# A four-layer attention kernel: the 16-head attention's first four heads get their stacked queries by halves of the tokens

## The chip, the cores and the metric

The kernel runs on one core of a Trainium2 chip. The metric is the device time of one execution in microseconds; of several runs the median is taken. The core has a matmul engine (PE, whose weight loads are listed as PEld), a vector engine (DVE), an engine for activations and copies (ACT), a general one (POOL) and a queue that only issues transfers (SP). Each runs its own instruction list in order; semaphores tie the lists together.

## The reference, cut to what matters

Four layers, each an attention and a feed-forward block with a residual. The change lies in the attention of the last layer: 2 sequences of 256 tokens (512 tokens in all), width 128, 16 heads of 8 columns, 512 keys per sequence.

```python
def _L3_xattn_ref(x, y, Wq, bq, Wkv, bkv, Wo, bo):
    N_HEADS = 16
    ...
    q = (jnp.einsum('bld,ed->ble', x, Wq) + bq).reshape(b, l, h, dh)
    kv = (jnp.einsum('bmc,ec->bme', y, Wkv) + bkv).reshape(b, m, h, 2 * dh)
    k, v = (kv[..., :dh], kv[..., dh:])
    scale = 1.0 / jnp.sqrt(jnp.asarray(dh, x.dtype))
    att = jax.nn.softmax(jnp.einsum('blhd,bmhd->blmh', q, k) * scale, axis=2)
    out = jnp.einsum('blmh,bmhd->blhd', att, v).reshape(b, l, d)
    return jnp.einsum('bld,ed->ble', out, Wo) + bo
...
x = x + _L3_xattn_ref(_layernorm(x, axis=-1), ctx_768, ...)
```

## The kernel before

The whole program is one list per engine, written out by hand; nothing reorders it, so what an engine does next is what the code says next. Tokens lie in four tiles of 128 (`T = 4`); a half is two tiles, which is one of the two sequences (`K5 = 256` tokens). The blocks are numbered 0 to 7, and the names of the 16-head attention, block 6, end in 6 or begin with `l6_`.

**Precision by stacking.** Queries and keys are split in three bf16 parts each (`q6_parts`, `k6_parts`), so that nine products of parts, stacked along the contraction axis (`R6` = 72 rows), give float32 scores in one bf16 matmul. `query6_stack` and `key6_stack` hold these rows for every head, three more rows take the negated row maximum, and 24 rows are zero.

**Where the stacked queries come from.** For heads 4 to 15 nine transfers issued by SP (line 1993, `l6_sp`) copy the parts into place, 96 KB each; they wait until the second half's parts are there, count `l6_q_stack`, and PE waits for all nine ahead of head 2's scores. For the first four heads (`F6 = 4`) PE does it instead: `l6_first_pe` multiplies the parts by 0/1 matrices (`sel6`), twelve matmuls of 512 tokens into the PSUM banks `S6_BANK` = 3, 4, 6, 7, and the banks are copied to `query6_stack`: heads 0 and 2 by ACT, 1 and 3 by DVE (`l6_first_copy`).

**The prologue in order.** The layer norm ahead of block 6 goes by halves. The first half's norm and query matmul (line 1998) lie in the last steps of block 5. After these DVE adds the second half's residual, takes its statistics, splits the first half's query (`l6_parts_dve(0)`, lines 2182 to 2188) while POOL computes the inverse deviation, and writes the second half's normalized rows (line 169). PE runs spare matmuls in between (`warm_pe`, line 188), then transposes these rows, ACT copies them to `xT` (line 206), PE multiplies by the query weights, DVE splits the second half, PE makes the stacks, ACT and DVE copy them.

**The head pipeline.** For each head, PE computes the scores of four token tiles by rows (`l6_row_scores_pe`, line 2019) into two alternating banks, DVE takes each tile's maximum (line 2149), POOL splits the four maxima in parts (`l6_parts_pool`, lines 2262 to 2265), PE turns them (`l6_turn_pe`, line 2025), and DVE copies them into the three extra rows of the stack (`l6_rows_dve`, line 2153). Only then come the scores proper, keys by queries (`l6_st_pe`, line 2034), with the maximum already subtracted; ACT takes their exponential (line 2232), and PE multiplies by the values (`l6_pv_pe`, line 2044). Maxima run two to three heads ahead. Heads 0 to 3 are written out, 4 to 11 run in a loop, 12 to 15 are written out. The transfer wait is this line in `l6_pe`:

```python
            l6_early_head_pe(pe, 1, False)
            pe.wait_ge(l6_q_stack, 16 * 9)
            l6_early_head_pe(pe, 2, True)
```

After its nine issues SP waits for them too, since the next block's weights go where the query parts lay (line 2352, then the issues of line 2346).

## Time and profile before

| | us |
|---|---|
| median of 3 runs (520.86 to 522.87) | 521.08 |
| the profiled execution | 519.56 |
| its span, first to last instruction | 517.8 |
| PE busy | 479.3 (93%) |
| DVE busy | 304.6 (59%) |
| ACT busy | 184.9 (36%) |
| POOL busy | 112.9 (22%) |

The span is 1.76 us shorter than the time of the same execution; that much lies around it. Granted TensorE clock over the span: 0.997 of full speed. All times in the rows further down are microseconds from the start of the span; block 6 begins at about 360 and the part that the diff touches ends at about 374. The "chain that ended last" of the profile is followed back from the last instruction, at each step to what released it.

### The profile page before, as it was taken

The page shows a single profiled execution, that of the slowest core. Times are in us where ns is not written, and L with a number is a line of the kernel's source. Part 1 is how long each engine was busy: PE and PEld are TensorE (multiplying, and loading weights), DVE is VectorE, ACT ScalarE, POOL GpSimd, SP SyncE. Part 2 cuts the span into 40 slices and gives each one's busy share as a digit, 9 for nine tenths or more (in the row PEclk, how much of TensorE's full clock was granted, in tenths as well). Part 3 has the DMA queues.
Part 4 walks back from the last instruction along what each step waited for, and adds up shares of the span by engine and source line. Part 5 has one row for each costly group of instructions (what it writes and reads, how often), then busy time and mean ns, then how long its engine had stood idle before and what let it go on. Part 6 is the DMA issues. An engine that isn't in the chain of part 4 may idle for free.

```text
span 517.8 us, 7809 instructions
## 1 busy us (share of the span) xinstructions
PE 479.3 (93%) x2689; PEld 312.8 (60%) x2706; DVE 304.6 (59%) x776; ACT 184.9 (36%) x359; POOL 112.9 (22%) x228
## 2 busy tenths in 40 slices
PE   7999999999999988888887899998789999889997
PEld 3666666666666545344553655687345555468996
DVE  2644546766666865786667432367776776265442
ACT  2534434434534534544422200120144445233331
POOL 2727300000000422761203380002122222110000
PEclk9999999999999999999999999999998999999999
DMA  8940000000000075000000096552350000003430
GB/s 258 357 149 1 0 2 0 1 0 2 0 2 0 1 223 138 0 1 1 0 1 0 17 312 102 66 77 39 48 144 1 0 0 1 1 2 123 123 123 20
DMA packets 24587, 30.24 MB, mean 58 GB/s; under 512 B 5179, under 2 KB 15995, under 8 KB 24299
## 3 DMA queue, kind: packets, MB, share of 16 engines
q1 hardware_dynamic: 24555, 29.82, 22.0%
q8 instruction: 19, 0.31, 0.3%
q14 instruction: 13, 0.11, 0.1%
HBM read 25.00 MB, written 0.29 MB: 49 GB/s over the span
## 4 chain that ended last, share of the span: by engine, by line
PE 80%; DVE 11%; ACT 4%; issue 3%; POOL 2%; DMA 1%; DVEq 0%; ACTq 0%; POOLq 0%
PE PS L329 11%; PE PS L303 10%; PE PS L1651 10%; PE PS L2044 6%; PE PS L317 5%; PE PS L2472 4%; PE PS L948 3%; PE PS L2034 3%; PE PS L2019 3%; PE PS L781 2%; PE PS L188 2%; DVE max L2149 2%; PE PS L1482 2%; PE PS L2484 1%; PE PS L309 1%
## 5 line engine op out<-in xcount | busy, mean ns | idle before, releaser
L298 ACT ACTIVATE room<-PS 128x512 f32<-128x512 f32 (+8 forms) x113 | 52.6, 484 | 117.4 <-PE PS L1651 29.2
L398 DVE TENSOR_REDUCE row_max<-PS 128x1 f32<-128x1024 f32 x32 | 39.2, 1224 | 38.8 <-PE PS L303 38.7
L303 PE MATMUL PS<-ctxT,room 96*128 96x512 f32 x128 | 60.2, 593 | 0.1
L1651 PE MATMUL PS<-weight_room,room 128*128 128x384 f32 (+1 forms) x256 | 58.5, 383 | 0.9 <-DVE room L1705 0.9
L329 PE MATMUL PS<-room,ctx_rows 128*96 128x256 f32 x256 | 57.9, 380 | 0.2 <-ACT room L298 0.2
L463 ACT ACTIVATE room<-PS,neg_max 128x1024 f32<-128x1024 f32 x32 | 35.6, 1113 | 58.4 <-DVE neg_max L400 58.4
L329 PEld LDWEIGHTS PS<-room,ctx_rows 128*96 128x96 f32 x256 | 41.3, 163 | 15.7 <-issue 3.5
L1651 PEld LDWEIGHTS PS<-weight_room,room 128*128 128x128 f32 x256 | 39.4, 191 | 17.6 <-DVE room L1705 1.8
L2149 DVE TENSOR_REDUCE max<-PS 128x1 f32<-128x512 f32 x64 | 40.9, 685 | 5.8 <-PE PS L2019 5.2
L2232 ACT ACTIVATE room<-PS 128x1024 f32<-128x1024 f32 x32 | 31.0, 1021 | 32.4 <-PE PS L2034 32.3
L317 PEld LDWEIGHTS PS<-ident,room 128*128 128x128 f32 x256 | 29.5, 141 | 10.4 <-ACT room L463 5.0
L404 DVE COPY room<-PS 128x512 f32<-128x512 f32 x32 | 21.9, 685 | 20.4 <-PE PS L317 20.4
L317 PE MATMUL PS<-ident,room 128*128 128x128 f32 x256 | 33.3, 273 | 0.2 <-ACT room L463 0.2
L188 PE MATMUL PS<-pick,identb 128*128 128x512 bf16 x127 | 32.9, 379 | 0.5
L303 PEld LDWEIGHTS PS<-ctxT,room 96*128 96x128 f32 x128 | 22.7, 190 | 16.5 <-issue 15.8
L2044 PE MATMUL PS<-room,value_head 128*32 128x256 f32 x256 | 31.0, 385 | 0.0
L948 PE MATMUL PS<-room,xT 128*128 128x512 f32 x64 | 29.0, 599 | 2.0 <-DVE room L1037 2.0
L182 POOL TENSOR_SCALAR rstd<-moments 128x2 f32<-128x2 f32 (+1 forms) x13 | 3.3, 253 | 113.8 <-DVE moments L162 113.8
L2019 PE MATMUL PS<-room 72*128 72x512 bf16 (+1 forms) x64 | 22.1, 391 | 3.6 <-DVE max L2149 2.9
L2044 PEld LDWEIGHTS PS<-room,value_head 128*32 128x32 f32 x256 | 13.7, 111 | 13.7 <-issue 4.1
L948 PEld LDWEIGHTS PS<-room,xT 128*128 128x128 f32 x64 | 11.7, 191 | 15.6 <-issue 9.3
L2472 PE MATMUL PS<-room,weight_room 128*128 128x160 f32 x128 | 19.4, 305 | 1.3 <-ACT room L298 1.3
(365 smaller groups left out, 750.7 us busy)
## 6 DMA issues: line engine op xcount, KB each, us to landing
weight_room<-in_L_ffn_W SPq DMA_DIRECT2D x24, 256.0 KB, 3.1
room<-comb_dram SPq DMA_DIRECT2D x10, 256.0 KB, 5.0
room<-room SPq DMA_DIRECT2D x9, 256.0 KB
room<-in_L_W_b SPq DMA_DIRECT2D x1, 2048.0 KB, 10.5
room<-in_L_W_first SPq DMA_DIRECT2D x1, 2048.0 KB, 16.0
wide<-comb_dram SPq DMA_DIRECT2D x4, 256.0 KB, 6.7
room<-weight_room SPq DMA_DIRECT2D x9, 96.0 KB
room<-comb5T SPq DMA_DIRECT2D x1, 768.0 KB
```

What stands on the lines that cost most here:

```text
L188: nc.tensor.matmul(bank(b), identb[:], pick5[:, 0:4, :], start=True, stop=True)
L298: return nc.scalar.activation(dst, src, ACT.Copy)
L303: ins = nc.tensor.matmul(bank(2 * (t % 2) + half), T_head[:, t * P:(t + 1) * P], ctxT[:, half * 512:(half + 1) * 512], start=True, stop=True)
L317: ins = nc.tensor.transpose(bank(4 + half)[:, q * P:(q + 1) * P], probs[:, t % 2, k * P:(k + 1) * P], ident[:])
L329: ins = nc.tensor.matmul(bank(6)[0:C, cols], ctx_rows[:, k, :], probsT[:, k, cols], start=(k == 0), stop=(k == MT - 1))
L398: link(nc.vector.tensor_reduce(row_max[:, t:t + 1], PS[:, 2 * (t % 2):2 * (t % 2) + 2, :], mybir.AxisListType.XY, ALU.max))
L948: nc.tensor.matmul(bank(i % 4), xT[:, t * P:(t + 1) * P], w1T[:, e, :], start=True, stop=True).then_inc(l3_hidden, 1)
L1651: ins = nc.tensor.matmul(bank(2 * half + q)[:, 0:width], scaled[:, n % 2, k * K5 + q * P:k * K5 + (q + 1) * P], w[:, e, :], start=(e == 0) ...
L2019: nc.tensor.matmul(bank(t % 2), query6_stack[0:R6, at(h), t * P:(t + 1) * P], key6_stack[0:R6, at(h), b * KB:(b + 1) * KB], start=True, st ...
L2044: ins = nc.tensor.matmul(bank(7)[rows, 0:K5], value_head[:, side, 4 * b + k, :], probs6[:, side, b, k * K5:(k + 1) * K5], start=(k == 0), ...
L2149: nc.vector.tensor_reduce(max6[:, side, t:t + 1], bank(t % 2), X, ALU.max).then_inc(l6_max, 1)
L2472: ins = nc.tensor.matmul(bank(2 * p + half)[:, c * CAP7:(c + 1) * CAP7], w[slot][:, chunk:chunk + P], x7T, start=True, stop=True)
```

## The change

Three things are altered in the prologue, and the rest of the kernel stands as it was.

First, the stacks of heads 0 to 3 are made by halves: `l6_first_pe(pe, half)` issues twelve matmuls of 256 tokens. The first half's run ahead of the second half's transposes, in place of six of the twelve spare matmuls; the second half's run in the middle of the row scores. Second, ACT makes all copies, eight of 256 tokens, one of them ahead of its copy of the second half's `xT`; DVE makes none. Third, the maxima of heads 0 and 1 are taken in the order of the table `FIRST6`: tiles 0 and 1 of both heads, then tiles 2 and 3, and the first two of them come ahead of the split of the second half's query on DVE. POOL starts head 0's parts after the sixth maximum rather than the fourth, as that is when head 0 is complete.

```diff
-        def l6_first_pe(pe):
+        def l6_first_pe(pe, half):
+            cols = slice(half * K5, (half + 1) * K5)
             pe.wait_ge(l6_value, MT + 2)
+            if half == 1:
+                pe.wait_ge(l6_first_copied, F6)
             for a in range(3):
-                pe.wait_ge(l6_q_parts, 3 + a + 1)
+                pe.wait_ge(l6_q_parts, 3 * half + a + 1)
                 for h in range(F6):
-                    ins = nc.tensor.matmul(bank(S6_BANK[h])[0:R6, :], sel6[:, h, a, :], q6_parts[:, a, :],
+                    ins = nc.tensor.matmul(bank(S6_BANK[h])[0:R6, cols], sel6[:, h, a, :], q6_parts[:, a, cols],
                                            start=(a == 0), stop=(a == 2))
                     if a == 2:
                         ins.then_inc(l6_q_ps, 1)
 
-        def l6_first_copy(eng, copy, h):
-            eng.wait_ge(l6_q_ps, h + 3)
-            copy(query6_stack[0:R6, h, :], bank(S6_BANK[h])[0:R6, :]).then_inc(l6_copied[h % 2], 1)
+        def l6_first_act(act, half, h):
+            cols = slice(half * K5, (half + 1) * K5)
+            act.wait_ge(l6_q_ps, (F6 + 1) * half + h + 2)
+            act_copy(query6_stack[0:R6, h, cols], bank(S6_BANK[h])[0:R6, cols]).then_inc(l6_first_copied, 1)
+
+        FIRST6 = ((0, 0), (0, 1), (1, 0), (1, 1), (0, 2), (0, 3), (1, 2), (1, 3))
+
+        def l6_first_rows_pe(pe, n):
+            h, t = FIRST6[n]
+            pe.wait_ge(l6_first_copied, F6 * (t // 2) + h + 1)
+            if n >= 2:
+                pe.wait_ge(l6_max, n - 1)
+            b = t // 2
+            nc.tensor.matmul(bank(t % 2), query6_stack[0:R6, h, t * P:(t + 1) * P], key6_stack[0:R6, h, b * KB:(b + 1) * KB],
+                             start=True, stop=True).then_inc(l6_row_scores, 1)
+
+        def l6_first_max_dve(dve, numbers):
+            for n in numbers:
+                h, t = FIRST6[n]
+                dve.wait_ge(l6_row_scores, n + 1)
+                nc.vector.tensor_reduce(max6[:, h, t:t + 1], bank(t % 2), X, ALU.max).then_inc(l6_max, 1)
...
         def l6_pe(pe):
+            pe.wait_ge(x_updated, 6 * T)
+            l6_first_pe(pe, 0)
+            ln_pe(pe, 6, 2, 1)
             l6_query_pe(pe, 1)
-            l6_first_pe(pe)
             pe.wait_ge(l6_k_stack, 16 * 11)
-            pe.wait_ge(l6_copied[0], 1)
-            l6_row_scores_pe(pe, 0, 0, free=False)
-            l6_row_scores_pe(pe, 0, 1, free=False)
-            warm_pe(5, 2)
-            l6_row_scores_pe(pe, 0, 2)
-            warm_pe(5, 2)
-            l6_row_scores_pe(pe, 0, 3)
-            pe.wait_ge(l6_copied[1], 1)
-            for t in range(T):
-                warm_pe(5, 2)
-                l6_row_scores_pe(pe, 1, t)
+            l6_first_rows_pe(pe, 0)
+            l6_first_rows_pe(pe, 1)
+            warm_pe(2, 2)
+            l6_first_rows_pe(pe, 2)
+            warm_pe(2, 2)
+            l6_first_rows_pe(pe, 3)
+            l6_first_pe(pe, 1)
+            for n in range(4, 8):
+                warm_pe(2, 2)
+                l6_first_rows_pe(pe, n)
             l6_turn_pe(pe, 0)
...
         def l6_dve(dve, link):
+            l6_first_max_dve(dve, (0, 1))
             l6_parts_dve(dve, link, 1)
-            for h in (1, 3):
-                l6_first_copy(dve, nc.vector.tensor_copy, h)
-            l6_max_dve(dve, 0, 0, first=True)
-            l6_max_dve(dve, 1, 1, first=True)
+            l6_first_max_dve(dve, range(2, 8))
             l6_rows_dve(dve, 0)
...
         def l6_act(act):
-            for h in (0, 2):
-                l6_first_copy(act, act_copy, h)
+            l6_first_act(act, 0, 0)
+            ln_act(act, 6, 1)
+            for h in range(1, F6):
+                l6_first_act(act, 0, h)
+            for h in range(F6):
+                l6_first_act(act, 1, h)
...
         def l6_parts_pool(pool, link, h, side, turned=True):
-            pool.wait_ge(l6_max, T * h + T)
+            pool.wait_ge(l6_max, 6 if isinstance(h, int) and h == 0 else T * h + T)
...
-            warm_pe(4, 12)
-            ln_pe(pe, 6, 3, 1)
+            warm_pe(4, 6)
             l6_pe(pe)
```

On PE, from the spare matmuls after block 5 on, before. L188 is a spare matmul, L196 a transpose of normalized rows, L1998 the query matmul, L2006 the stacks, L2019 row scores.

```order
L188 MATMUL PS<-pick5,identb 128x512 x12
L196 MATMUL PS<-ident,xn 128x128 [waits ln_rows,ln_xT]
L188 MATMUL PS<-pick5,identb 128x512
L196 MATMUL PS<-ident,xn 128x128 [waits ln_rows]
L188 MATMUL PS<-pick5,identb 128x512 x3
L1998 MATMUL PS<-xT,wq6T 128x256 [waits ln_xT]
L2006 MATMUL PS<-weight_room,sel6 72x512 [waits l6_q_parts,l6_value]
L2006 MATMUL PS<-weight_room,sel6 72x512 x3
...
L2019 MATMUL PS<-room2,room 128x512 [waits l6_copied_even,l6_k_stack]
```

The same stretch of PE, after; L2011 are the stacks, L1999 the query matmul, L2031 row scores.

```order
L188 MATMUL PS<-pick5,identb 128x512 x6
L2011 MATMUL PS<-weight_room,sel6 72x256 [waits l6_q_parts,l6_value,x_updated]
L2011 MATMUL PS<-weight_room,sel6 72x256 x3
...
L196 MATMUL PS<-ident,xn 128x128 [waits ln_rows,ln_xT]
...
L1999 MATMUL PS<-xT,wq6T 128x256 [waits ln_xT]
L2031 MATMUL PS<-room2,room 128x512 [waits l6_first_copied,l6_k_stack]
L2031 MATMUL PS<-room2,room 128x512 [waits l6_first_copied]
...
L2031 MATMUL PS<-room2,room 128x512 [waits l6_max,l6_first_copied]
...
L2011 MATMUL PS<-weight_room,sel6 72x256 [waits l6_q_parts,l6_first_copied,l6_value]
```

The first half's stacks moved ahead of the transposes, the first row scores follow the query matmul at once, and the second half's stacks stand behind four row scores.

On DVE, from the second half's normalized rows (L169) on, before. L2182 to L2188 split the query, L2013 copies a stack, L2149 takes a maximum, L2153 copies the turned maxima.

```order
L169 TENSOR_SCALAR xn<-x,moments,rstd 128x128 [waits ln_rstd]
L169 TENSOR_SCALAR xn<-x,moments,rstd 128x128
L2182 TENSOR_SCALAR weight_room<-PS,bq6 128x256 [waits late_loaded,l6_q_ps]
L2184 SCALAR_TENSOR_TENSOR weight_room<-PS,bq6,weight_room 128x256 [waits dve_chain]
L2186 CAST weight_room<-weight_room 128x256 [waits dve_chain]
L2188 TENSOR_TENSOR weight_room<-weight_room 128x256 [waits dve_chain]
L2013 CAST room<-PS 72x512 [waits l6_q_ps] x2
L2149 TENSOR_REDUCE max6<-PS 128x1 [waits l6_row_scores] x8
L2153 COPY room<-PS 3x512 [waits l6_max_turned] x2
```

The same stretch of DVE, after; L2207 to L2213 split the query, L2038 takes a maximum, L2178 copies the turned maxima.

```order
L169 TENSOR_SCALAR xn<-x,moments,rstd 128x128 [waits ln_rstd]
L169 TENSOR_SCALAR xn<-x,moments,rstd 128x128
L2038 TENSOR_REDUCE max6<-PS 128x1 [waits l6_row_scores] x2
L2207 TENSOR_SCALAR weight_room<-PS,bq6 128x256 [waits late_loaded,l6_q_ps]
L2209 SCALAR_TENSOR_TENSOR weight_room<-PS,bq6,weight_room 128x256 [waits dve_chain]
L2211 CAST weight_room<-weight_room 128x256 [waits dve_chain]
L2213 TENSOR_TENSOR weight_room<-weight_room 128x256 [waits dve_chain]
L2038 TENSOR_REDUCE max6<-PS 128x1 [waits l6_row_scores] x6
L2178 COPY room<-PS 3x512 [waits l6_max_turned] x2
```

Two maxima now stand ahead of the second half's split, and the two copies between the split and the maxima are gone.

## Rows read from the trace of the kernel before

**Rows 1.** Chain that ended last, prologue: start us, us, what held it

```profile
363.02 0.30 PE PS L196
...
364.29 0.54 PE PS L1998 x2
...
364.86 0.50 DVE weight_room L2182
...
365.55 2.38 PE PS L2006 x10
...
367.94 1.28 DVE room L2013 x2
369.23 5.03 DVE max L2149 x8
...
374.87 1.03 PE PS L2034 x8
```

**Rows 2.** Timeline of DVE: start, us, engine, line, operation, count, [idle before <-releaser]

```profile
362.19 0.42 DVE L2188 TENSOR_TENSOR weight_room<-weight_room 128x256 bf16<-128x256 f32 x1 [0.15 <-DVE weight_room L2186]
...
366.46 0.43 DVE L2188 TENSOR_TENSOR weight_room<-weight_room 128x256 bf16<-128x256 f32 x1
...
369.15 5.11 DVE L2149 TENSOR_REDUCE max<-PS 128x1 f32<-128x512 f32 x8
...
381.89 0.43 DVE L2153 COPY room<-PS 3x512 bf16<-3x512 bf16 x1 [1.03 <-PE PS L2025]
```

**Rows 3.** Timeline of PE, same columns

```profile
364.13 0.69 PE L1998 MATMUL PS<-xT,wq6T 128*128 128x256 f32 x2
...
368.46 0.59 PE L2019 MATMUL PS<-room 72*128 72x512 bf16 x2
...
373.37 0.39 PE L2025 MATMUL PS<-identb,weight_room 128*128 128x128 bf16 x4
374.87 1.03 PE L2034 MATMUL PS<-room 99*128 99x256 bf16 x8 [1.11 <-DVE room L2153]
...
382.42 1.03 PE L2034 MATMUL PS<-room 99*128 99x256 bf16 x8
383.29 0.79 PE L2019 MATMUL PS<-room 72*128 72x512 bf16 x2
384.01 1.92 PE L2044 MATMUL PS<-room,value_head 128*32 128x256 f32 x16
```

**Rows 4.** Timeline of ACT, then of POOL, same columns

```profile
363.68 0.38 ACT L206 ACTIVATE xT<-PS 128x256 f32<-128x256 f32 x1 [8.33 <-PE PS L196]
...
371.74 0.21 POOL L2262 TENSOR_TENSOR weight_room<-max,zero 128x4 bf16<-128x4 f32 x1 [8.77 <-DVE max L2149]
...
372.61 0.21 POOL L2265 TENSOR_TENSOR weight_room<-rest,weight_room 128x4 bf16<-128x4 f32 x1
```

**Rows 5.** Timeline of SP's queue, same columns; then its wait: us, times, longest

```profile
365.43 6.63 SPq L1993 DMA_DIRECT2D room<-weight_room  x9
381.36 0.35 SPq L2346 DMA_DIRECT2D weight_room<-in_L_ffn_W  x1
...
SPq L2352 <- DMA room<-weight_room: 9.2, 1, 9.2
```

**Rows 6.** Windows from SP's first issue on: busy by engine; clock, DMA share, GB/s

```profile
365.40:379.40 14.00, 11.15 (x61) 5.55 (x62) 10.86 (x19) 3.58 (x5) 3.10 (x10) 1.00 0.50 63
379.40:380.60 1.20, 1.20 (x12) 0.60 (x12) 1.03 (x2) 1.20 (x2) 0.63 (x4) 1.00 0.21 29
```

**Rows 7.** Windows of 1 us after head 2's scores, same columns (PE busy first)

```profile
387.00:388.00 1.00, 0.39 (x1) 0.10 (x1) 1.00 (x2) 0.00 (x0) 0.00 (x0) 1.00 0.55 176
...
389.00:390.00 1.00, 0.79 (x5) 0.51 (x5) 1.00 (x3) 0.00 (x0) 0.37 (x2) 0.86 0.00 0
390.00:391.00 1.00, 1.00 (x7) 0.69 (x6) 0.49 (x1) 0.46 (x1) 0.00 (x0) 0.50 0.00 0
...
393.00:394.00 1.00, 1.00 (x12) 0.59 (x10) 0.60 (x2) 0.00 (x0) 0.01 (x1) 0.93 0.00 0
```

More of the change, by code:

```diff
@@ L2138, in l6_pe, with l6_max_dve @@
             for t in range(T):
[L2139 removed]
+                pe.wait_ge(l6_copied[t % 2], t // 2 + 1)
                 ins = nc.tensor.matmul(bank(5)[:, t * P:(t + 1) * P], o6T[:, t * P:(t + 1) * P], wo6T[:], start=True, stop=True)
             ins.then_inc(l6_y, 1)
[L2143 to L2145 removed]
+        def l6_max_dve(dve, h, side, tiles=range(T)):
+            if 0 in tiles:
                 dve.wait_ge(l6_max_parts, h - 1)
```

10 lines of the change are left out of this document (3 added, 7 removed).

## The prediction, made before the changed kernel ran

> **What bounds the kernel now.** I read the chain that ended last first, in the stretch from the end of block 5 to head 2 of block 6. From 363.02 to 374.87 it runs through one engine at a time: second half's transposes, query matmul, DVE's split, PE's stacks, DVE's two stack copies, eight maxima in a row, the copy of the turned maxima (not among the rows there, as it is like the one at 381.89), and only then head 0's scores at 374.87 [rows 1]. DVE is busy nearly without a break from 367.94 on, so two things there are on the path in full: the 1.28 us of copies and the eight maxima, which follow each other every 0.64 us (5.11 over 8) [rows 2]. Then I read what else head 2 waits for, since the program has one more wait there: the nine transfers of `l6_sp`. SP's first issue is at 365.43, half a microsecond after the second half's split begins at 364.86 [rows 1, 5]. SP then waits 9.2 us for the landing and issues the next loads at 381.36 [rows 5]. PE starts head 2's scores at 382.42, right behind DVE's copy of the turned maxima, which ends at 381.89 + 0.43 = 382.32 [rows 2, 3]. So in the kernel before the transfers are there about 1.0 us ahead of need. That slack decides this case.
>
> **The first half's stacks move ahead of the transposes.** Twelve matmuls of 256 tokens take the place of six spare ones. Head 2's scores show eight matmuls of 256 tokens in 1.03 us, so one takes 0.11 to 0.13 us [rows 3]. The last four can start when the first half's split ends, 362.19 + 0.42 = 362.61, and take about 0.45 us: 363.1, against 363.02 for the first transpose before [rows 1, 2]. Price: 0.1 us on the path, between 0 (if the transposes wait for their rows anyway) and 0.5. ACT copies one 72x256 stack ahead of its copy for `xT`. The nearest row is that copy, 128x256 in 0.38 us; the stack is ready at about 362.95 (362.61 and one matmul with its drain, some 0.3), so ACT is free again by 363.4, ahead of 363.68 + 0.1 [rows 4]. Nothing, hidden by the transposes; if that cover were gone, up to 0.38 us.
>
> **The first maxima come ahead of the second split.** Before, DVE stood idle until the query was there, at 364.86. After, the first row scores follow the query matmul on PE. A pair of them took 0.59 us where one is some 0.39 long, so one behind another costs 0.2 us [rows 3]. The first maximum can start at 364.86 + 0.1 + 0.2 = 365.1 or 365.2, two take 1.28, and the split starts at 366.4. It is **1.5 us late** (1.4 to 1.9). Queued behind it: the second half's stacks on PE, six maxima on DVE, and on SP all nine transfer issues.
>
> **The rest of the prologue.** The split lasts from 364.86 to 366.46 + 0.43 = 366.89, so 2.03 us, and will end at 368.4 [rows 1, 2]. The two stack copies, 1.28 us, are off DVE, and so is the wait for the stacks before them, 367.94 - 366.89 = 1.05 us. ACT has the second half's first stack ready at 368.4 + 0.35 (PE) + 0.4 = 369.2, while DVE takes the two maxima left over from the first half until 368.4 + 1.28 = 369.7; the row scores of 0.39 between them leave at most 0.1 us of gap. The sixth maximum ends at about 371.1 and the last at 372.4, against 374.26 before. Head 0's four maxima are complete with the sixth. POOL's four steps took 371.74 to 372.82, 1.08 us, which gives 372.25; the turn takes PE 0.39, DVE's copy 0.43, and 0.1 lies between its end and PE's start, as from 382.32 to 382.42 [rows 2, 3, 4]. Head 0's scores then start at about 373.3 instead of 374.87: a **gain of 1.5 us**, between 1.2 and 1.7. What follows to head 2 (turn 1, POOL's parts 1, maxima of head 2) keeps its distances, as POOL gets the last maximum 1.9 us earlier. PE therefore comes to the transfer wait at 382.42 - 1.5 = 380.9.
>
> **The transfers move the other way.** Their issue hangs on the second half's split, by the same semaphore as before. SP needs 6.63 us to issue nine, and from the first issue to the last bytes the stream runs at 63 GB/s for 14 us with a tail behind it [rows 5, 6]. So the stream, not the issues, sets its length, and starting it 1.5 us later moves the landing from 381.36 to 382.9 (382.8 to 383.3). The last row with bytes of it ends at 380.6 [rows 6], 0.75 us ahead of SP's next issue; if PE can go on from there, the landing counts as 382.1. I take 382.9, since SP's wait ended with the issue at 381.36 and nothing else stood before it on that queue. Head 2's scores then start at 383.0, or 382.2 by the other bound: **+0.55 us** against 382.42, or -0.2. One small thing comes back: head 2's scores were followed by two row scores of head 4 that took 0.79 us, because the second waited for a maximum of head 3; without it they take 0.59 [rows 3]. By the time of the new wait these maxima are long done: -0.2 us. From the values of head 1 on (384.01, 1.92 us) the distances are as before.
>
> **Sum.** -1.5 of prologue, +2.05 of waiting for the transfers, -0.2 behind them: +0.35 us, between -0.4 and +0.9. Against the profiled execution's 519.56 us (517.8 of span and 1.76 around it) that is 519.9. The median of the runs shown stands 1.52 us above that execution; I carry the same step there: 521.08 + 0.35 = **521.4 us**. A measurement of this kernel can tell about 0.5%, 2.6 us, from no change, so this is no change.
>
> **Rival 1: the transfers keep up, and the gain stands.** If the stream were quicker when it starts later, or PE could pass before the semaphore I read, the 1.5 us would stay: 519.6. For it: its share of the transfer engines is only 0.50 [rows 6], so there is idle capacity. Against it: no other traffic runs in that stretch whose going would free anything, and the nine copies are the same. The Trainium skill ("DMA: Bandwidth & Descriptors", section "Where 436 GB/s comes from") says that for transfers within SBUF a fabric limit of 435 GB/s binds; by that the nine copies, 9 x 96 KB, would need an estimated 2 us and would never be waited for. This trace doesn't agree: 63 GB/s over 14 us.
>
> **Rival 2: the wait costs PE its clock; slower.** PE now stands still for some 2.0 us at the transfer wait, about 380.9 to 382.9. Some microseconds later the kernel before already shows the clock falling: after a stretch with PE busy at 0.39 of a microsecond the granted clock goes from 1.00 (2.4 GHz) to 0.50 (1.2 GHz), from 389 until into 393 [rows 7]. That dip gave away 0.14 + 3 x 0.5 + 0.07 = 1.7 us of clock, counting the microsecond from 389, three at 0.50 and the one from 393. Should the standstill bring a second such dip, with head 1's values (1.92), head 2's scores (1.03) and the row scores at 1.2 GHz, it costs 1.7 us or, if all of the nearly 3.7 us of PE work up to head 3's maxima doubles, 3.6. That gives 521.4 + 1.7 = 523.1, at most 525.0. It decides at the standstill: without a pause of over a microsecond there, it doesn't come. Against it: PE stands idle for 1.11 us ahead of 374.87 [rows 3], and the clock stays at 1.00 through all of the 14 us window around it [rows 6]. The Trainium skill ("TensorE: Matmul & The Clock Gate", section "HAM oscillation — how this bites in real kernels") holds that a PE that waits for transfers between bursts of matmuls falls back to the lower clock and pays it at every such wait. By that rule rival 2 is what happens; the trace of before shows one pause that had this effect and one that had not.
>
> **Rival 3: the dip that is there now goes away.** The pattern of PE's work ahead of 389 changes a little, as everything shifts, so the dip [rows 7] may not come. 521.4 - 1.7 = 519.7. Nothing in the change aims at it.
>
> **Rival 4: the change doesn't bring the prologue forward.** If ACT's eight copies or the first stacks hold up the path by one copy at each half (0.38 each), the split starts at 366.8 and the landing is at 383.3: +0.75, 521.8. It lies in the forecast's own range, as the transfers set the end either way.
>
> **How the numbers follow.** Forecast 0.62 (521.4, itself between 520.7 and 522.0), rival 1 0.14 (519.6), rival 2 0.12 (523.1), rival 3 0.09 (519.7), rival 4 0.03 (521.8). The range has to take in rivals 1 and 3 below and the middle of rival 2 above: 519.4 to 523.2. Outside lie rivals 1 and 3 together (517.9) and the far end of rival 2, about 1 in 10. Faster by over 0.5% means below 518.5, which only those two together give, with some room for the gain being larger than I read it: 0.07. Slower by over 0.5% means above 523.7, the upper half of rival 2: 0.07. Within: 0.86.
>
> **What would show it.** In the changed kernel's profile: head 0's scores start near 373.3 and the eighth maximum ends near 372.4 (right if within 0.4); SP's first of nine issues lies near 367.0 and its next load near 382.9; head 2's scores start near 383.0 and the chain names the transfer, not DVE's copy, as what released them. If head 2's scores start near 381 the gain stands and I misjudged the stream; if they start near 383 with a granted clock of 0.50 behind them, rival 2 has come. I am wrong as a whole if the wait at head 2 is not on the chain at all.

## The result, and the profile after

The changed kernel took a median of 527.13 us (526.68 to 529.12) beside 520.97 us for the kernel before on the same chip (520.84 to 522.87): a ratio of 1.0108, interval [1.0068, 1.0148]. The forecast was 521.4 us. The same file, measured twice more, gave less: ratio 0.9988 [0.9927, 1.0048], then 1.0037 [1.0004, 1.0070], where three of twelve runs (527.4 to 529.3 us) are left out as slow. Over the three sessions all its 20 runs have a mean of 524.9 us (519.5 to 529.3) and the 46 of the kernel before one of 521.6 us (517.9 to 526.1). So the change costs some 3 us, 0.6%, or some 2 us without its five longest runs, and single executions spread over 8 to 10 us. Session by session the means differ by +6.1, -0.6 and +3.5 us, so the size of the loss is not firm. Two things have to be explained: a small loss in place of nothing, and the spread.

The profiled execution of the changed kernel took 529.12 us, 9.56 more than that of before. Where they lie shows on VectorE (DVE), whose last additions to the residual of block 5 and first ones of block 6 bracket block 6. The timeline of DVE in the kernel before (start, us, operation, count, idle before it and its releaser):

```profile
359.40 0.48 DVE L1816 TENSOR_TENSOR x<-x,PS 128x128 f32<-128x128 f32 x2 [1.53 <-PE PS L1651]
...
449.43 0.88 DVE L2221 TENSOR_TENSOR x<-x,PS 128x128 f32<-128x128 f32 x4 [0.91 <-PE PS L2140]
```

and in the changed one, with the prologue between:

```profile
364.32 0.48 DVE L1816 TENSOR_TENSOR x<-x,PS 128x128 f32<-128x128 f32 x2 [1.52 <-PE PS L1651]
...
370.07 1.29 DVE L2038 TENSOR_REDUCE max<-PS 128x1 f32<-128x512 f32 x2 [2.02 <-PE PS L2031]
371.28 0.47 DVE L2207 TENSOR_SCALAR weight_room<-PS,bq 128x256 bf16<-128x256 f32 x1
...
374.67 2.65 DVE L2038 TENSOR_REDUCE max<-PS 128x1 f32<-128x512 f32 x4 [0.17 <-PE PS L2031]
...
458.98 0.88 DVE L2244 TENSOR_TENSOR x<-x,PS 128x128 f32<-128x128 f32 x4 [0.91 <-PE PS L2165]
```

Block 6 begins 364.32 - 359.40 = 4.92 us later, in front of all that the change touches, and lasts 94.66 instead of 90.03 us, 4.63 more. From here on **marks** are counted from block 6's start, that first row.

The 4.92 us arise in the first microseconds of the execution, in code that is the same. Timeline of TensorE (PE) there, before:

```profile
8.64 1.10 PE L309 MATMUL PS<-xT,A_head 128*96 128x512 f32 x2 [0.69 <-ACT xT L206]
...
11.11 3.63 PE L303 MATMUL PS<-ctxT,room 96*128 96x512 f32 x8
```

and after:

```profile
9.12 2.02 PE L309 MATMUL PS<-xT,A_head 128*96 128x512 f32 x2 [0.69 <-ACT xT L206]
...
13.87 5.78 PE L303 MATMUL PS<-ctxT,room 96*128 96x512 f32 x8
```

The same matmuls take 2.02 for 1.10 and 5.78 for 3.63 us, and what follows them starts 19.48 - 14.57 = 4.91 us later. That PE ran there at its lower level (1.2 GHz) for longer is read from these durations alone: the views print a granted clock of 1.00 in both, but the clock records of the trace begin only at 18.2 us here and at 7.4 us before. The changed kernel doesn't do this always: in another of its executions (e4, below) block 6 begins at 359.64.

Inside block 6, the chain that ended last in the changed kernel (start, us, what held it) now runs through the transfers, where it ran through DVE's maxima before [rows 1]:

```profile
371.84 0.71 SPq L1994
...
377.62 11.34 DMA room<-weight_room
389.00 1.05 PE PS L2059 x8
```

SP's queue, and then its wait (us, times, longest), against [rows 5]:

```profile
371.84 6.45 SPq L1994 DMA_DIRECT2D room<-weight_room  x9
389.02 0.35 SPq L2374 DMA_DIRECT2D weight_room<-in_L_ffn_W  x1
```

```profile
SPq L2380 <- DMA room<-weight_room: 10.7, 1, 10.7
```

PE's timeline, against [rows 3]:

```profile
378.24 1.03 PE L2059 MATMUL PS<-room 99*128 99x256 bf16 x8 [0.61 <-DVE room L2178]
...
385.06 0.60 PE L2044 MATMUL PS<-room 72*128 72x512 bf16 x2
389.00 1.05 PE L2059 MATMUL PS<-room 99*128 99x256 bf16 x8 [3.35 <-DMA room<-weight_room]
...
390.52 3.44 PE L2069 MATMUL PS<-room,value_head 128*32 128x256 f32 x16
```

Head 0's scores start at mark 13.92 instead of 15.47, 1.55 earlier. SP starts its transfers at 7.52 instead of 6.03 and issues its next loads at 24.70 instead of 21.96, 17.2 us after the first issue where before it was 15.9. PE stands still for 3.35 us and begins head 2's scores at 24.68 instead of 23.02: 1.66 us later. Of the 4.63 us of block 6 that leaves 3.0 behind the transfers. There the granted clock falls. Windows of 1 us of the changed kernel (length, PE busy, its weight loads, DVE, ACT, POOL; then the granted clock, the transfers' share, GB/s), against [rows 7]:

```profile
391.00:392.00 1.00, 1.00 (x8) 0.51 (x6) 0.66 (x2) 0.58 (x1) 0.00 (x0) 0.50 0.86 294
...
398.00:399.00 1.00, 1.00 (x6) 0.76 (x5) 0.69 (x1) 0.12 (x1) 0.00 (x0) 0.50 0.00 0
...
404.00:405.00 1.00, 1.00 (x9) 0.54 (x6) 0.28 (x2) 0.00 (x0) 0.24 (x1) 1.00 0.00 0
```

Two stretches at 1.2 GHz, 3.4 us from 390.2 and 6.8 us from 397.1, where before had one of 3.4 from 389.7.

### The profile page after: what moved, and what is told of

It is laid out like the page before. It is cut to its first block, busy times and chain, and to the rows that moved or that the text cites. A ratio compares the mean times of both kernels' runs of the same rounds, so it can differ in the third digit from the quotient of the medians.

```text
span 527.4 us, 7848 instructions
## 1 busy us (share of the span) xinstructions
PE 487.5 (92%) x2712; PEld 316.6 (60%) x2712; DVE 303.4 (58%) x774; ACT 186.2 (35%) x365; POOL 112.9 (21%) x228
## 4 chain that ended last, share of the span: by engine, by line
PE 79%; DVE 9%; ACT 3%; DMA 3%; issue 3%; POOL 1%; SPq 1%; DVEq 0%; ACTq 0%; POOLq 0%
PE PS L303 11%; PE PS L329 11%; PE PS L1651 10%; PE PS L2069 6%; PE PS L317 5%; PE PS L2500 4%; PE PS L948 3%; PE PS L2059 2%; PE PS L2044 2%; DMA room<-weight_room 2%; PE PS L781 2%; PE PS L188 2%; PE PS L1482 2%; PE PS L309 2%; PE PS L2512 1%
## 5 line engine op out<-in xcount | busy, mean ns | idle before, releaser
L298 ACT ACTIVATE room<-PS 128x512 f32<-128x512 f32 (+8 forms) x119 | 54.0, 475 | 127.6 <-PE PS L1651 29.2
L303 PE MATMUL PS<-ctxT,room 96*128 96x512 f32 x128 | 62.3, 611 | 0.0
L2174 DVE TENSOR_REDUCE max<-PS 128x1 f32<-128x512 f32 x56 | 35.9, 685 | 9.1 <-PE PS L2044 8.5
L303 PEld LDWEIGHTS PS<-ctxT,room 96*128 96x128 f32 x128 | 23.5, 197 | 17.9 <-issue 17.2
L2069 PE MATMUL PS<-room,value_head 128*32 128x256 f32 x256 | 33.7, 410 | 0.0
L188 PE MATMUL PS<-pick,identb 128*128 128x512 bf16 x130 | 33.4, 379 | 0.1
L2044 PE MATMUL PS<-room 72*128 (+1 forms) x56 | 19.4, 398 | 3.0 <-DVE max L2174 2.5
L2059 PE MATMUL PS<-room 99*128 99x256 bf16 (+1 forms) x128 | 17.6, 282 | 4.0 <-DMA room<-weight_room 3.3
```

The lines of the kernel that those rows point to most:

```text
L188: nc.tensor.matmul(bank(b), identb[:], pick5[:, 0:4, :], start=True, stop=True)
L298: return nc.scalar.activation(dst, src, ACT.Copy)
L303: ins = nc.tensor.matmul(bank(2 * (t % 2) + half), T_head[:, t * P:(t + 1) * P], ctxT[:, half * 512:(half + 1) * 512], start=True, stop=True)
L2069: ins = nc.tensor.matmul(bank(7)[rows, 0:K5], value_head[:, side, 4 * b + k, :], probs6[:, side, b, k * K5:(k + 1) * K5], start=(k == 0), ...
L2174: nc.vector.tensor_reduce(max6[:, side, t:t + 1], bank(t % 2), X, ALU.max).then_inc(l6_max, 1)
```

## The experiments

**Theory A** says that the loss hangs on the late second split: it makes the transfers late, PE waits, and the clock falls behind the wait. **Theory B** puts the loss on something else in the new prologue. Where an expectation uses further letters, its own words say what they hold. Edits are against the changed kernel unless the text says otherwise.

**e1, the second split first.** This undoes the order that makes the transfers late and keeps the rest.

```diff
         def l6_dve(dve, link):
-            l6_first_max_dve(dve, (0, 1))
             l6_parts_dve(dve, link, 1)
-            l6_first_max_dve(dve, range(2, 8))
+            l6_first_max_dve(dve, range(8))
```

> The changed kernel with one part undone: DVE splits the second half's query first and takes all eight first maxima after it. Theory A (the transfers of the stacked queries start late, and PE's standstill ahead of head 2 then costs the clock): SP's first issue comes back to about 0.6 us after the query, as in the kernel before, the landing comes 1.5 us earlier than in the changed kernel relative to the end of block 5, PE stands still 0.5 to 1.7 us instead of 3.35, the long stretch at 1.2 GHz shrinks to about the one of before, and the time is 520 to 522 us. Rival B (the stacks by halves, ACT's eight copies or the order of the maxima cost the time wherever the transfers land): about 527 us, as the changed kernel.

Measured: 522.88 us (519.53 to 523.77), ratio 0.9994 [0.9940, 1.0049]. The transfers start at mark 6.11 again. But in the profiled execution the clock fell in the prologue, behind a wait of PE for the maxima. PE's timeline:

```profile
369.26 0.38 PE L2031 MATMUL PS<-room 72*128 72x512 bf16 x1 [1.94 <-DVE max L2038]
370.13 2.74 PE L2011 MATMUL PS<-weight_room,sel 128*72 128x256 bf16 x12
...
383.74 3.62 PE L2069 MATMUL PS<-room,value_head 128*32 128x256 f32 x16
```

The twelve stack matmuls take 2.74 us and head 1's values 3.62 (1.92 before, [rows 3]); head 2's scores come at 27.30, long after the landing at 23.48. B's time did not come, but this is no clean proof of A.

**e2, matmuls without use in the wait**, so that PE doesn't stand still.

```diff
             l6_early_head_pe(pe, 1, False)
+            pe.wait_ge(l6_max_rows, 3)
+            for _ in range(28):
+                nc.tensor.matmul(bank(2)[:, 256:512], identb[:], pick5[:, 0:2, :], start=True, stop=True)
             pe.wait_ge(l6_q_stack, 16 * 9)
```

> The changed kernel with 28 spare matmuls of 256 columns (about 3 us of PE work whose result nobody reads) just ahead of PE's wait for the transfers. Theory A in two halves: the landing is as late as in the changed kernel (so 1.7 us on the path), but PE does not stand still, the clock stays at 2.4 GHz behind the wait, and the stretch at 1.2 GHz shrinks to that of before or less: 522.5 to 524.5 us. Rival C (late landing alone, the clock has no part in it): 527 us, no change. Rival B: 527 us too.

Measured: 527.70 us (525.32 to 528.67), ratio 1.0092 [1.0041, 1.0142]: a miss. PE's timeline:

```profile
378.14 1.91 PE L2059 MATMUL PS<-room 99*128 99x256 bf16 x8
...
385.49 3.23 PE L2146 MATMUL PS<-pick,identb 128*128 128x256 bf16 x28
388.56 1.04 PE L2059 MATMUL PS<-room 99*128 99x256 bf16 x8
```

The clock had fallen at 378, ahead of the spares: head 1's scores took 1.91 us. The spares then stood in the path: the transfers landed at mark 24.90, and head 2's scores start at 27.75. A standstill at the transfers is not needed for a fall.

**e3, late transfers in the kernel before.** Against before, SP waits for the first maximum.

```diff
             sp.dma_start(query6_stack[R6:TOP6, :, :], zeros.broadcast_to([TOP6 - R6, H6, N])).then_inc(l6_k_stack, 16)
+            sp.wait_ge(l6_max, 1)
             for a in range(3):
```

> The kernel before with one wait added: SP issues the nine transfers only after the first maximum of head 0 (about 4.4 us later than before), nothing else changed. Theory A: PE stands still 3.4 to 4.6 us ahead of head 2's scores, and a second stretch at 1.2 GHz follows: 3.4 to 4.6 us of wait and 1.7 to 3.6 us of clock give 526 to 529 us. Late landing without the clock: 524 to 525.5 us. Rival B: the transfers are off the path, 521 us.

Measured: 529.94 us (528.29 to 532.81), ratio 1.0147 [1.0091, 1.0202], as A expects. The queue of SP and PE's timeline:

```profile
374.46 6.47 SPq L1994 DMA_DIRECT2D room<-weight_room  x9
```

```profile
391.65 1.89 PE L2035 MATMUL PS<-room 99*128 99x256 bf16 x8 [4.76 <-DMA room<-weight_room]
```

Late transfers alone give such a loss and more: PE stands still for 4.76 us, head 2's scores come at mark 27.65 (23.02 before) and run at 1.2 GHz (1.89 us), and block 6 lasts 98.68 us. Here too the stream was 17.2 us long, not 15.9.

**e4 and e6, the changed kernel again; e5, the kernel before again**, without an edit: what repeats?

> The changed kernel as it is, for a second profile on the same chip as the other three. All theories: 526.5 to 527.5 us. Its profile tells which part of the first profile's loss repeats: the 1.2 GHz stretch over the first 18 us of the program, which lies in code that the change does not touch, should be gone if it was chance; the landing 17 us after SP's first issue and the 1.2 GHz stretch behind the standstill should be there again if theory A holds.

> The kernel before, unchanged, for a second profile and more times. In five profiles of other versions the transfers landed 17.1 to 17.4 us after SP's first issue, in the one profile of before 15.9. Theory D (the path effect of the change is small; what differs between executions is how many stretches at 1.2 GHz they meet): here too the landing takes about 17.2 us, so that PE waits for the transfers already in the kernel before, by about 0.3 us; block 6 takes 90 to 92 us; runs from 519.5 to 526 us. If 15.9 repeats, the slack of 1 us of the first profile is real.

> The changed kernel, unchanged, beside before on one chip. Theory D: head 0's scores start 13.9 us after block 5's last addition (15.5 in before), the landing is 24.6 us after it, head 2's scores follow at once; the runs spread from 519.5 to 527 us with the granted clock, and the ratio to before is 1.00 to 1.007. Theory A as it stood after the first result (the standstill brings a long stretch at 1.2 GHz every time): 526 to 528 us in every run.

Measured: e4 521.78 us (519.47 to 524.63), ratio 0.9988 [0.9927, 1.0048]; e5 521.58 us, 1.0005 [0.9981, 1.0029]; e6 525.20 us (519.64 to 529.29), 1.0037 [1.0004, 1.0070]. e4's time missed what all theories gave (526.5 to 527.5 us), e5's stream missed the 17.2 us of theory D, and e6's ratio came as theory D had it. DVE's two brackets in e4:

```profile
359.64 0.48 DVE L1816 TENSOR_TENSOR x<-x,PS 128x128 f32<-128x128 f32 x2 [1.52 <-PE PS L1651]
...
449.78 0.88 DVE L2244 TENSOR_TENSOR x<-x,PS 128x128 f32<-128x128 f32 x4 [0.91 <-PE PS L2165]
```

PE's timeline there:

```profile
377.07 1.91 PE L2059 MATMUL PS<-room 99*128 99x256 bf16 x8
...
379.77 3.63 PE L2069 MATMUL PS<-room,value_head 128*32 128x256 f32 x16
...
384.56 1.05 PE L2059 MATMUL PS<-room 99*128 99x256 bf16 x8 [0.35 <-DMA room<-weight_room]
```

In this execution (519.92 us) the stretch at 1.2 GHz came at 376.6, while PE had to wait for the transfers anyway: head 1's work grew into the standstill, of which 0.35 us is left, and block 6 lasts 90.14 us. Head 2's scores start at 24.92, as late as ever. The profile of e6 (527.44 us) is like the first one again. PE's timeline there:

```profile
386.71 1.89 PE L2059 MATMUL PS<-room 99*128 99x256 bf16 x8 [3.56 <-DMA room<-weight_room]
```

Block 6 begins at 361.81 there, so head 2's scores start at mark 24.90. They run at 1.2 GHz: a stretch of 6.8 us begins at 385.0, in the standstill, and a second one of 6.8 us at 395.3. Block 6 lasts 95.53 us.

So the late landing repeats, and where the stretch falls decides by several microseconds: two of the changed kernel's three profiles lose time to a fall at the standstill or right behind it, and one does not. In e5 the stream of the kernel before was 16.1 us long again, so the 15.9 was no accident, and that the changed kernel's is longer needs a cause:

```profile
366.77 6.72 SPq L1993 DMA_DIRECT2D room<-weight_room  x9
382.83 0.35 SPq L2346 DMA_DIRECT2D weight_room<-in_L_ffn_W  x1
```

**e7, the kernel before with spare matmuls** in its early heads; **e10, the changed kernel with the like and more**, so that the clock stays up and the path alone is left to compare. e7's edit against before:

```diff
+        def spare_pe(count):
+            for _ in range(count):
+                nc.tensor.matmul(bank(2)[:, 256:512], identb[:], pick5[:, 0:2, :], start=True, stop=True)
...
             l6_turn_pe(pe, h + 1)
+            if more:
+                pe.wait_ge(l6_max_rows, h + 2)
             l6_row_scores_pe(pe, h + 2, 2)
+            if more:
+                spare_pe(4)
             l6_row_scores_pe(pe, h + 2, 3)
...
                 for t in range(T):
+                    spare_pe(4)
                     l6_row_scores_pe(pe, h + 3, t)
```

e10 has these, and beside them:

```diff
+                if a == 1:
+                    spare_pe(3)
                 pe.wait_ge(l6_q_parts, 3 * half + a + 1)
...
+            spare_pe(6)
             l6_turn_pe(pe, 0)
             pe.wait_ge(l6_first_copied, 2 * F6)
+            spare_pe(5, 7)
...
+                if t >= 2:
+                    spare_pe((0, 0, 6, 3)[t], 7)
                 l6_row_scores_pe(pe, 2, t)
             l6_early_head_pe(pe, 1, False)
+            pe.wait_ge(l6_max_rows, 3)
+            spare_pe(26)
             pe.wait_ge(l6_q_stack, 16 * 9)
...
-            warm_pe(4, 6)
+            warm_pe(4, 8)
```

> The kernel before with four spare matmuls of 256 columns ahead of each of five row scores of heads 4 and 5, where PE waits for DVE's maxima (and one wait, for the turned maxima, that these spare matmuls need). Theory D: the stretch at 1.2 GHz that begins near 390 in before goes, worth 1.7 us, or half of that if a part of the executions had none: 519.5 to 521.5 us and a smaller spread than before. Rival: that stretch comes from somewhere else, or the spare matmuls lie on the path: 522 to 524 us.

> The changed kernel with spare matmuls (results that nobody reads) in every place where PE waits, from the end of block 5 to head 3, the standstill ahead of head 2 among them. Theory D: most executions show no stretch at 1.2 GHz in block 6; head 2's scores still start 24.7 to 25.2 us after block 5's last addition; the time is that of the run of before with spare matmuls (520.5) plus 1.7 us, 521 to 523 us, 2 to 3 us under the changed kernel. Rival: the clock falls all the same, or the spare matmuls lie on the path, 525 us.

Measured: e7 520.46 us (518.48 to 523.06), ratio 0.9972 [0.9948, 0.9996]; e10 521.66 us (520.05 to 525.14), 0.9994 [0.9966, 1.0022]. Neither profile has a stretch at 1.2 GHz in block 6. e7's rows on DVE, then PE:

```profile
359.33 0.48 DVE L1816 TENSOR_TENSOR x<-x,PS 128x128 f32<-128x128 f32 x2 [1.52 <-PE PS L1651]
...
448.45 0.88 DVE L2230 TENSOR_TENSOR x<-x,PS 128x128 f32<-128x128 f32 x4 [0.91 <-PE PS L2149]
```

```profile
382.35 1.03 PE L2034 MATMUL PS<-room 99*128 99x256 bf16 x8
...
383.94 1.92 PE L2044 MATMUL PS<-room,value_head 128*32 128x256 f32 x16
```

and e10's:

```profile
360.70 0.48 DVE L1816 TENSOR_TENSOR x<-x,PS 128x128 f32<-128x128 f32 x2 [1.52 <-PE PS L1651]
...
451.60 0.88 DVE L2261 TENSOR_TENSOR x<-x,PS 128x128 f32<-128x128 f32 x4 [0.91 <-PE PS L2182]
```

```profile
385.66 1.05 PE L2065 MATMUL PS<-room 99*128 99x256 bf16 x8 [0.52 <-DMA room<-weight_room]
```

e10 has head 2's scores at mark 24.96 and block 6 in 90.90 us; e7 has 23.02 and 89.12. So with the clock up on both sides the change costs **1.78 us on the path**: 1.94 at head 2's scores, 0.16 back behind them. This is one profile on each side. The runs give a little less: the means lie 1.5 us apart (521.79 and 520.34), the ratios 0.22% or 1.1 us, with intervals that overlap, and e10's five best runs (520.05 to 520.57) 1.2 to 1.6 us above e7's four best (518.48 to 519.36). Beside e10, the profiled execution of the changed kernel took 94.66 - 90.90 = 3.76 us more in block 6, with 10.2 us at 1.2 GHz.

**e8, e11 and e12: can the earlier heads be had without the late transfers?** The nine transfers fill the stack of heads 4 to 15 alone, so head 2's scores don't read them: the first to do so are head 4's row scores, right behind. e8 is e1's order with e7's spares and the transfer wait moved to that place:

```diff
             l6_st_pe(pe, h, 1)
+            if more:
+                spare_pe(8)
+                pe.wait_ge(l6_q_stack, 16 * 9)
             l6_row_scores_pe(pe, h + 2, 0)
...
             l6_early_head_pe(pe, 1, False)
-            pe.wait_ge(l6_q_stack, 16 * 9)
             l6_early_head_pe(pe, 2, True)
```

e11 is this with e10's spares ahead of the wait; e12 is e11 with the second half's stacks ahead of the row scores that wait for the first maxima:

```diff
             l6_first_rows_pe(pe, 1)
-            warm_pe(2, 2)
-            l6_first_rows_pe(pe, 2)
-            warm_pe(2, 2)
-            l6_first_rows_pe(pe, 3)
             l6_first_pe(pe, 1)
-            for n in range(4, 8):
+            for n in range(2, 8):
```

> The changed kernel with DVE's split ahead of all eight first maxima, PE's wait for the transfers moved behind head 2's scores, eight spare matmuls ahead of that wait and the spare matmuls of the run beside it. Theory D: the transfers start as early as in before, the prologue keeps its 1.5 us, the wait is covered by head 2's scores (0.9 us) and the clock holds: block 6 takes 87.5 to 89 us, the time is 517.5 to 520 us. Rival: something else in the change holds the end: 521 us or more.

> The same spare matmuls, DVE's split ahead of all eight first maxima, and the wait for the transfers behind head 2's scores. Theory D: head 2's scores start 21.5 to 22.5 us after block 5's last addition, the row scores of head 4 follow the landing at 23.4 (16.1 to 17.3 us after the first issue), 0.5 us earlier than in before; 518 to 520 us with few stretches at 1.2 GHz. Rival: 521 us or more.

> As the run beside it, but PE makes the second half's stacks right behind the first two row scores, so that it reads the query parts while the first transfers do, as in the kernel before. If this overlap is what makes the nine transfers take 16.0 us in before and 17.2 in the versions with the stacks elsewhere, they take 16.0 here, and the time is 0.5 to 1 us under the run beside it; otherwise 17.2 us and the same time.

Measured: e8 521.43 us (518.76 to 525.46), ratio 1.0010 [0.9973, 1.0048], a miss: in its profile the clock fell at 369.9 and 380.2, as in e1. e11 520.68 us (518.98 to 523.71), 0.9984 [0.9957, 1.0011], over the 520 expected; its profile has one such stretch, 3.4 us from 370.9. e12 **519.34 us** (517.88 to 520.72), **0.9958 [0.9928, 0.9987]**: the best version, 0.4% under the kernel before. Its DVE and PE timelines:

```profile
361.15 0.48 DVE L1816 TENSOR_TENSOR x<-x,PS 128x128 f32<-128x128 f32 x2 [1.53 <-PE PS L1651]
...
449.69 0.88 DVE L2256 TENSOR_TENSOR x<-x,PS 128x128 f32<-128x128 f32 x4 [0.91 <-PE PS L2178]
```

```profile
382.47 1.05 PE L2065 MATMUL PS<-room 99*128 99x256 bf16 x8
...
384.62 0.60 PE L2050 MATMUL PS<-room 72*128 72x512 bf16 x2 [0.23 <-DMA room<-weight_room]
...
385.16 1.92 PE L2075 MATMUL PS<-room,value_head 128*32 128x256 f32 x16
```

Head 2's scores start at 21.32, 1.70 ahead of before, the wait behind them is down to 0.23 us, and block 6 lasts 88.54 us. Against e7, with the clock up on both sides, that is 89.12 - 88.54 = 0.58 us of path: so the earlier heads can be had, with the split first on DVE, the stacks that it feeds first on PE and the wait where the data are read, but two thirds of the 1.70 us are given back behind head 2's scores. The rows show where: head 4's row scores can't start before the landing, at mark 23.47, and head 1's values follow at 24.01, in e7 at 24.61, so 0.60 us earlier. The length of the stream, 17.4 us, still holds the path there. The rest of e12's gain (2.2 us by its ratio) is put down to the clock, as in e7; that is not shown, and the two ratios' intervals overlap.

**e9, the kernel before with its transfers 1.5 us later**: does a later start make the stream longer?

```diff
             for a in range(3):
-                sp.wait_ge(l6_q_parts, 3 + a + 1)
+                sp.wait_ge(l6_q_parts, 6)
```

> The kernel before with one change: SP issues the nine transfers when all three parts of the second half's split are there, 1.5 us later than before, which is the delay that the changed kernel brings. Nothing else changes. Theory D: the landing moves by 1.5 us and, if the transfers themselves take 17.2 us instead of 16.0 when they start later, by 2.7; head 2's scores start 24.0 (16 us) or 25.2 us (17.2 us) after block 5's last addition instead of 23.0; with the clock as it falls, 522 to 526 us, a good part of the changed kernel's loss. If the late transfers are not the cause, 521 us.

Measured: 522.60 us (518.03 to 523.79), ratio 0.9990 [0.9961, 1.0019]. SP's queue:

```profile
368.65 6.45 SPq L1993 DMA_DIRECT2D room<-weight_room  x9
384.14 0.35 SPq L2346 DMA_DIRECT2D weight_room<-in_L_ffn_W  x1
```

With the first issue at mark 7.51, as in the changed kernel, the stream takes 15.5 us, the shortest of all profiles, and lands just in time: head 2's scores stay at 23.02, where the expectation had 24.0 or 25.2. (Block 6 still lasts 91.67 us, with 6.8 us at 1.2 GHz from 391.3.) So a start 1.5 us later doesn't lengthen the stream. That it costs nothing on the path hangs on the 15.5: with the 15.9 of before the landing would be at mark 23.44, and head 2's scores some 0.4 us late, near what was forecast. The step that failed is the length.

**e13, the kernel before with all stacks copied by ACT; e14, the changed kernel with two of the second half's copies on DVE; e15, e12 with the same.** What sets the length? e13 against before, then the core of e14:

```diff
             l6_parts_dve(dve, link, 1)
-            for h in (1, 3):
-                l6_first_copy(dve, nc.vector.tensor_copy, h)
...
         def l6_act(act):
-            for h in (0, 2):
+            for h in range(F6):
                 l6_first_copy(act, act_copy, h)
```

```diff
+        def l6_second_dve(dve):
+            for h in (1, 3):
+                dve.wait_ge(l6_q_ps, F6 + 1 + h + 2)
+                nc.vector.tensor_copy(query6_stack[0:R6, h, K5:N], bank(S6_BANK[h])[0:R6, K5:N]).then_inc(l6_first_dve, 1)
...
             l6_parts_dve(dve, link, 1)
+            l6_second_dve(dve)
             l6_first_max_dve(dve, range(2, 8))
...
-            for h in range(F6):
+            for h in (0, 2):
                 l6_first_act(act, 1, h)
```

> The kernel before with one part of the change alone: ACT copies all four stacks (512 tokens each), DVE none. In four profiles of versions in which DVE copies stacks (each of them the kernel before or nearly so) the nine transfers took 15.4 to 16.1 us from first issue to landing, in nine profiles of versions where it doesn't, or where the transfers start only after these copies, 17.1 to 17.4. If the copies on DVE beside the first transfers are the cause, they take 17.1 to 17.4 us here; if it is something else in the changed program, 15.4 to 16.1. The time is 520 to 523 us by either, as the landing stays within 0.5 us of need.

> The changed kernel with DVE making two of the second half's four copies (heads 1 and 3, 256 tokens each), right behind the second split, while the first transfers start; ACT makes the other six. If DVE's copies beside the first transfers are the cause of the shorter stream: 15.4 to 16.1 us from first issue to landing, head 2's scores 23.6 to 23.9 us after block 5's last addition, 1 to 2 us off the time of the changed kernel (522 to 524 us). If not: 17.1 to 17.4 us, 24.7 to 25, and 524 to 526 us.

> The fastest version so far (stacks before rows, spare matmuls, split first; 519.3 us), with the same two copies on DVE. If they shorten the stream by 1.2 us, the landing is at 22.2 us after block 5's last addition instead of 23.4, and 0.5 us may be left of it behind DVE's 0.7 us of copies: 518.5 to 519.5 us. If not, 0 to 0.7 us slower than that version.

Measured: e13 520.67 us (519.28 to 522.40), ratio 0.9992 [0.9969, 1.0015]; e14 522.26 us (520.08 to 524.86), 1.0012 [0.9982, 1.0042]; e15 520.17 us (518.60 to 523.75), 0.9971 [0.9939, 1.0003]. SP's queue in e13:

```profile
365.41 6.45 SPq L1993 DMA_DIRECT2D room<-weight_room  x9
382.55 0.35 SPq L2344 DMA_DIRECT2D weight_room<-in_L_ffn_W  x1
```

and in e14, with DVE's copies there:

```profile
369.67 6.71 SPq L1995 DMA_DIRECT2D room<-weight_room  x9
385.82 0.35 SPq L2390 DMA_DIRECT2D weight_room<-in_L_ffn_W  x1
```

```profile
371.63 0.75 DVE L2027 CAST room<-PS 72x256 bf16<-72x256 f32 x2 [0.50 <-PE PS L2012]
```

Taking DVE's copies out of the kernel before makes its stream 17.1 us long; putting two back into the changed kernel makes it 16.15, with head 2's scores at 23.66 instead of 24.68. e15's stream is 16.15 as well, but its time missed the 518.5 to 519.5 us expected. DVE's copies stand ahead of the maxima there: head 0's scores start at mark 14.86 instead of 13.81 in e12, head 2's at 22.37 instead of 21.32, and PE no longer waits for the landing, at 22.26. All profiles fall in two groups:

| stacks copied by DVE beside the first transfers | stream, SP's first issue to its next, us |
|---|---|
| yes: before, e5, e7, e9, e14, e15 | 15.9, 16.1, 16.1, 15.5, 16.15, 16.15 |
| no: after, e1, e2, e3, e4, e6, e8, e10, e11, e12, e13 | 17.2, 17.4, 17.4, 17.2, 17.4, 17.3, 17.4, 17.5, 17.4, 17.4, 17.1 |

In e3 DVE does copy, but is done before the transfers start. e12 speaks against another reading, that PE's reading of the same parts beside the transfers sets the length: PE makes its second half's stacks beside the first transfers, as in before, and the stream stays at 17.4.

e13 and e14 move copies from one engine to the other, so by themselves they leave open whether DVE's copies shorten the stream or ACT's further ones lengthen it. e3 speaks for the first: ACT's copies too are over there, at 373.41, before SP's first issue, and the stream is long.

Nor are the copies as such shown to be the cause. The difference does not lie in their own time: DVE's end 3.8 us behind SP's first issue in before, and in the eight microseconds from the fourth on the stream moves 64 to 66 GB/s in the six profiles with them and 59 to 62 in the eleven without. And the same two groups differ in other traffic. The transfer queues of before in the 14 us from SP's first issue on (packets, MB, share of 16 engines) have this line:

```profile
q14 instruction: 1, 0.01, 0.5%
```

It is a fetch of 8 KB of instructions, at 368.99. In each of the six profiles such a fetch on q14 begins 1.0 to 3.7 us behind SP's first issue; in the eleven others none begins in the first 15.0 us behind it, and one comes only as the stream's last bytes go (e3 has one 1.7 us ahead of the first issue as well). So moving the copies may do no more than shift the moment of a fetch, and the fetch among the first transfers may be what shortens the stream. No run separates the two.

## Why the prediction was right or wrong, point by point

Times of the changed kernel stand here less the 4.92 us by which block 6 began later, so that they can be laid beside the forecast's.

- **Prologue: right.** Second split at 366.36 (forecast 366.4), SP's first issue at 366.92 (367.0), last maximum done at 372.40 (372.4), head 0's scores at 373.32 (373.3), PE at the transfer wait at 380.74 (380.9). The 1.5 us are gained as worked out, though the hit on head 0's scores is in part luck: the terms named behind the sixth maximum (371.1, then 1.08, 0.39, 0.43 and 0.1) add up to 373.1.
- **The -0.2 behind the wait: right in size**, 0.16 between e10 and e7; the two row scores of head 4 take 0.60 us in e10 and 0.79 in e7.
- **The transfers: wrong, and here the sum failed.** The step took the stream's 15.9 us over from before, as the issues, the bytes and the rate were the same. It came out at 17.2 to 17.5. The landing is 1.2 to 1.5 us later than forecast, head 2's scores at +1.66 (e10: +1.94 against e7) in place of +0.55, and the path costs 1.78 us in place of 0.35. The cause lay in an edit that the working counted as pure gain: the stack copies go from DVE to ACT, and with them what made the stream some 1.2 us shorter (e13, e14), be it the copies or the instruction fetch that falls beside them. The sentence "no other traffic runs in that stretch whose going would free anything" looked only at what might slow the transfers, and missed the fetch at 368.99; nothing was asked about what had sped them up.
- **The range's upper end (382.8 to 383.3 for the landing): too tight.** One execution's length of a stream was used as a constant, with a tail of 0.5 us.
- **Rival 1 (the gain stands): fell.** The transfers don't keep up; they are longer. The sentence on the fabric limit of the Trainium skill ("DMA: Bandwidth & Descriptors", section "Where 436 GB/s comes from") has no support here either, with nine copies in 17.2 us.
- **Rival 2 (the wait costs PE its clock): its direction came, with a chance that was too low.** In the profiled execution the clock falls 1.2 us after the standstill of 3.35 us and again at 397.1, and block 6 pays 3.0 us for it behind head 2. The prices foreseen were 1.7 and, at most, 3.6. e6's profile is alike: the clock falls in a standstill of 3.56 us. But a fall is not bound to the standstill as the rival said: in e4 the stretch comes before the wait and costs nearly nothing, and in e2 it comes with no standstill at the transfers at all. On the mean of the runs 3.2 - 1.8 = 1.4 us remain for the clock (0.3 without the five longest runs); its mean over the recorded executions is 0.988 in the changed kernel and 0.992 in the one before. The rule of the Trainium skill ("TensorE: Matmul & The Clock Gate", section "HAM oscillation — how this bites in real kernels"), that a PE waiting for transfers between bursts pays at every such wait, agrees with this profile, with e6's and with e3's (standstills of 3.35, 3.56 and 4.76 us, the fall in them or 1.2 us behind). The falls of e2 and e4 came ahead of any wait for transfers, and in e4 only 0.35 us of that wait was left.
- **Rival 3 (the dip near 389 goes away): came only where spares were put in.** Block 6 has no such stretch in e7, e10, e12 and e15; in e4 it only lies elsewhere, at mark 17 instead of 30.
- **Rival 4 (ACT's copies hold up the path): fell**; eight copies held up nothing: the split is on time.
- **The base.** The working set 0.35 us against one execution of 519.56 us, and the median shown stood 1.52 above it. The kernel before itself runs from 517.9 to 526.1 us with the clock. A range of 3.8 us for a single median was narrower than what the kernel's own executions spread over. Of the 6.2 us of the first comparison the path explains 1.8. In the profiled execution the rest is 4.92 us at its start and 3.0 in block 6, behind stretches at 1.2 GHz; what it was in the other three runs was not seen.

**Open:** why the stream is shorter with DVE's copies beside its first transfers, by the copies or by the instruction fetch there, and what decides in which stretch an execution gets the lower clock. No run tells these apart.

## What to carry to other kernels

A wait on transfers is to be priced with the transfers' length in their new neighbourhood: ask for every edit near them what it takes away from beside them, not only what it adds. When an engine's work is put ahead of a step on which a queue of transfers hangs, the queue's slack is spent first; the better order here left that step first, brought forward what it feeds, and put the wait where the data are read (e12: 0.58 us of path, -0.4% with the clock held). Where the clock moves an execution by more than the change does, compare marks within a block at the same clock level, over many runs, and hold the clock with spare matmuls on both sides before reading a loss of 2 us.

## What the hardware showed that was not expected

- Nine copies within SBUF took 15.5 to 16.15 us from first issue to landing where DVE copied two stacks of 72 partitions out of PSUM beside the first of them, and 17.1 to 17.5 us where it did not: 6 profiles against 11, with e13 and e14 as the direct tests. The same 6 have an 8 KB instruction fetch among the first transfers, and the 11 have none.
- The same program's first 15 us can take 4.7 us longer, with matmuls at 1.83 times their duration (2.02 for 1.10 us): in two executions of the changed kernel block 6 begins at 364.32 and at 359.64.
- Spare matmuls in PE's gaps, which compute nothing, made the kernel before 0.28% faster (e7, [0.9948, 0.9996]).
